# A four-layer graph network: sums added and scaled in PSUM banks, stepped one-hots, other DMA pieces, unrolled gathers

### What does this kernel compute?

```python
x = ln(x + L0(x))   # two GCN convolutions: relu(segment_sum((h @ W)[src] * dis[src]*dis[dst], dst) + b), with self loops
x = ln(x + L1(x))   # 10 steps: h = 0.9 * segment_sum((h*nsrc)[src], dst) * ndst + 0.1 * h0
x = ln(x + L2(x))   # 3 layers: m = relu([x[dst], x[src], edge_attr] @ Wm + b); x = relu([x, segment_sum(m)] @ Wu + b)
x = ln(x + L3(x))   # attention: softmax over the edges of one dst, weighted sum, x @ W_out.T + b_out
```

### What does the change do?

Six things are done. (1) In `gcn1` and `gcn2` the sum of gathered and self part is made by two matmuls into one bank, and the row factor, the relu and the next factor are applied in that bank; the scan of `gcn1` and that of `appnp_end` read the bank. `gcn1` copies the bank to SBUF for the store. (2) `appnp_end` adds its state by a second matmul, with a scaled copy of `center`. (3) `gcn2` spreads its totals by a maximum, without the masking operation before it. (4) In the counting stage half of the 256-wide comparisons become ScalarE signs and the other half steps; the counts are then differenced by a few matmuls. (5) The pieces of the node table and of the copy of `x` are cut in multiples of 16 rows or 64 partitions. (6) The propagation passes' gathers are unrolled and read their indices from the resident list, without a load of them; in all gathers the padded block takes 16 rows in place of 128.

```diff
+FEW = 16
+def rows_of(n):
+    return FEW if n >= FULL else P
...
-                    pieces = [(0, part) for part in range(4)] + [(1, part) for part in range(2)]
+                    pieces = [[(0, P, i * quarter, quarter)] for i in range(4)] + \
+                             [[(P, 64, i * 2 * quarter, 2 * quarter)] for i in range(2)]
+                    pieces[0].append((P + 64, HI - P - 64, 0, LO))
...
-                    XR = N_NODES // (2 * HT)
+                    XR = N_NODES // (2 * HT) // 16 * 16
...
+                            nc.scalar.activation(oh[:, c % UNR, 1, LO:LO + 2 * P], ramp[:, 0:2 * P], ACT.Sign,
+                                                 bias=less[:, 1, bass.DynSlice(t * (2 * HC) + c, 1)]
+                                                 ).then_inc(S["stepped"], 1)
...
-                                nc.vector.tensor_scalar(oh[:, n % UNR, k, LO:LO + 2 * P], ramp[:, 0:2 * P],
-                                                        hi[:, k, bass.DynSlice(col, 1)], None,
-                                                        ALU.is_equal).then_inc(S["onehot"], 1)
+                                if not by_scalar(n, k):      # k == 1 goes to ScalarE
+                                    last = nc.vector.tensor_scalar(oh[:, n % UNR, k, LO:LO + 2 * P], ramp[:, 0:2 * P],
+                                                                   hi[:, k, bass.DynSlice(col, 1)], 2.0, ALU.is_gt, ALU.mult)
+                                last.then_inc(S["onehot"], 1)
...
# appnp_pass
-                            hold(sp, (S["scaled"], freed2(t, u, 1)))
-                            sp.dma_start(I[:, u, :], idx_src_gl[:, bass.DynSlice((2 * t + u) * 2 * QJ, 2 * QJ)]
-                                         ).then_inc(S["idx"][u], 16)
-                    with pool.Fori(0, NS // 2) as t:
+                    for t in range(NS // 2):
-                            hold(pool, (S["idx"][u], t * 16 + 16), (S["scaled"], freed2(t, u, 1)))
+                            hold(pool, (S["scaled"], freed2(t, u, 1)))
-                                    out=G[:, u, q, :], out_offset=None, in_=tin[:, :],
-                                    in_offset=bass.IndirectOffsetOnAxis(ap=I[:, u, q:q + 1], axis=0),
+                                    out=G[0:r, u, q, :], out_offset=None, in_=tin[:, :],
+                                    in_offset=bass.IndirectOffsetOnAxis(ap=idx_src_gl[0:r, c + q:c + q + 1], axis=0),
...
# node_pass, TensorE
-                            mm("mm", psM, [(W1b[:], at(Y))], ["u"], ["read"])
+                            mm("mm", psM, [(W1b[:], at(X)), (W1b[:], at(AG))], ["v0", "agg_d", "agg_s"], ["read"])
-                            mm("mm", psM, [(W2b[:], at(Y))], ["u"], ["read"])
+                            mm("mm", psM, [(W2b[:], at(X)), (W2b[:], at(AG))], ["agg_d", "agg_s"], ["read"], ["state"])
-                                mm("cent", psM, [(center[:], at(Y))], ["y"], ["read"] if kind == "appnp_end" else [])
+                                    mm("cent", psM, [(grown[:], at(X)), (center[:], at(Y))], ["u1"], ["read"], ["state"])
# ScalarE
-                            ac("relu", at(H), bank(psM), ACT.Relu, B1, ["mm"], ["v"])
+                            ac("relu", bank(psM), bank(psM), ACT.Relu, B1, ["u"])
+                            for u, h in units:
+                                hold(act, (S["v"], md(t, u, h)), (S["xkept"][u], kept_at(t)))
+                                nc.scalar.copy(XO[:, u, cols(h)], psM[u][h][:]).then_inc(S["kept_v"], 1)
-                            ac("relu", at(H), bank(psM), ACT.Relu, B2, ["mm"], ["b_flip", "scanned"])
+                            ac("relu", bank(psM), bank(psM), ACT.Relu, B2, ["u"])
-                            ac("msg", at(MG), bank(psT), ACT.Relu, BM + nxt, ["msg_mm"], ["scanned"])
+                            ac("msg", bank(psT), bank(psT), ACT.Relu, BM + nxt, ["msg_mm"])
# VectorE
-                            if i < len(units):
+                            if i < len(units) and kind != "gcn2":      # the masking of the totals
-                                    op0=ALU.mult, op1=ALU.add).then_inc(S["agg_d"], 1)
+                                    op0=ALU.mult, op1=ALU.max if kind == "gcn2" else ALU.add).then_inc(S["agg_d"], 1)
-                            for one in units:
-                                ve("u1", tt(at(Y), at(AG), at(X), ALU.add),
-                                   ["agg_d", "agg_s"] + (["v0"] if kind == "gcn1" else []), [], ["state"], us=[one])
-                                ve("u", tt(at(Y), at(Y), at(R), ALU.mult), ["u1"], [], ["row"], us=[one])
+                            ve("u", tt(bank(psM), bank(psM), at(R), ALU.mult), ["mm"], [], ["row"])
-                                ve("y", stt(at(Y), at(X), 1.0 + ALPHA, at(Y), ALU.mult, ALU.add), ["u1"], [], ["state"],
-                                   us=[one])
-                            ve("v", tt(at(XO), at(H), at(R), ALU.mult), ["relu"], [], [], "xkept")
+                            ve("v", tt(bank(psM), bank(psM), at(R), ALU.mult), ["relu"])
-                            ve("y", stt(at(Y), at(XS), 2.0, at(H), ALU.mult, ALU.add), ["relu"], [], ["skipped"])
+                            ve("y", stt(at(Y), at(XS), 2.0, bank(psM), ALU.mult, ALU.add), ["relu"], ["var"], ["skipped"])
-                            data, need = (at(XO, wide), "v") if kind in ("first", "gcn1") else (at(MG, wide), "msg")
+                            data, need = {"gcn1": ((lambda u, h: psM[u][h][wide, :]), "kept_v"),
+                                          "appnp_end": ((lambda u, h: psT[u][h][wide, :]), "msg"),
+                                          }.get(kind, (at(MG, wide) if MG is not None else None, "msg"))
```

More of the change, by code:

```diff
@@ L283, in edge_view @@
             return r[:, bass.DynSlice(2 * t + u, 1), :, :].rearrange("p s h j -> p (s h) j")
-        UNR = 4
+        UNR = 5
         HT, HC = 20, 10
@@ L290, in build @@
         AW = D + EDGE_DIM
-        with stage(["onehot", "counted", "flipped", "flip_read", "chain"],
+        with stage(["onehot", "stepped", "counted", "flipped", "flip_read", "chain"],
                    ["got", "attr"], ["kept", "attr_kept", "xcopied"]) as (block, S, sbt, pst):
@@ L295, in build @@
             lo_i, hi_i = sbt("lo_i", [P, 2, NQ], i32), sbt("hi_i", [P, 2, NQ], i32)
-            lo, hi = sbt("lo", [P, 2, NQ]), sbt("hi", [P, 2, NQ])
+            lo, hi, less = sbt("lo", [P, 2, NQ]), sbt("hi", [P, 2, NQ]), sbt("less", [P, 2, NQ])
             ramp_i, ramp = sbt("ramp_i", [P, LO], i32), sbt("ramp", [P, LO], f16)
@@ L319, in build, with by_scalar, steps_by @@
             nothing = sbt("nothing", [P, HALF], f16)
+            step_up, step_on = sbt("step_up", [P, P]), sbt("step_on", [P, P])
+            assert (2 * HC) % UNR == 0
+            def by_scalar(c, k):
+                return k == 1
+            def steps_by(c, k):
+                return c + 1
             with ExitStack() as s2:
@@ L366, in _ @@
                     early = HT + 2
-                    pieces = [(0, part) for part in range(4)] + [(1, part) for part in range(2)]
-                    assert 2 * (NS // 2 - early) == len(pieces)
+                    quarter = LO // 4
+                    pieces = [[(0, P, i * quarter, quarter)] for i in range(4)] + \
+                             [[(P, 64, i * 2 * quarter, 2 * quarter)] for i in range(2)]
+                    pieces[0].append((P + 64, HI - P - 64, 0, LO))
+                    assert 2 * (NS // 2 - early) == len(pieces) and HI > P + 64
                     with sp.Fori(1, early) as t:
@@ L375, in _ @@
                     sp.wait_ge(roots, 1)
-                    for i, (b, part) in enumerate(pieces):
+                    for i, piece in enumerate(pieces):
                         loads_of(early + i // 2, i % 2)
[L378 to L382, removed]
+                        for r0, parts, l0, width in piece:
+                            b, p0 = r0 // P, r0 % P
+                            sp.dma_start(node_table[r0 * LO:(r0 + parts) * LO, 0:NF]
+                                         .rearrange("(p l) f -> p l f", l=LO)[:, l0:l0 + width, :],
+                                         ntab[p0:p0 + parts, b * LO + l0:b * LO + l0 + width, :]).then_inc(stored, 16)
                     sp.wait_ge(rows_ok, 1)
@@ L385, in _ @@
                     sp.dma_start(rows["ndst_d"][:, :], degs[:, 1, :]).then_inc(stored, 16)
-                    sp.wait_ge(stored, 160)
+                    sp.wait_ge(stored, 16 * (len(pieces) + 5))
                     sp.wait_ge(src_listed, 16)
@@ L445, in _ @@
                             flip(t, u)
+                    pe.wait_ge(drawn, 3)
+                    pe.wait_ge(steps_out, 4)
+                    for k in range(2):
+                        for b in range(2):
+                            last = nc.tensor.matmul(psH[k][b][:], step_up[:], sq[:, k, b * LO:(b + 1) * LO],
```

(115 more changed lines are left out.)

52 lines of the change are left out of this document (38 added, 14 removed).

### Where does the old version spend its time?

How to read it: one execution, slowest core, us unless ns; L and a number is a source line. 1 busy time by engine, 2 the same in 40 slices (tenths; PEclk the granted TensorE clock), 3 DMA queues, 4 the chain that set the end, 5 groups by cost and what they waited for, 6 DMA issues and landing times. The chain is left out here.

```text
span 10767.3 us, 159812 instructions
## 1 busy us (share of the span) xinstructions
PE 7161.3 (67%) x25980; PEld 4427.5 (41%) x25980; DVE 6045.1 (56%) x9500; ACT 3874.9 (36%) x7917; POOL 7297.4 (68%) x7207
## 2 busy tenths in 40 slices
PE   6813244566676767676767676753677888877798
PEld 2412222334454545454544444542333434323476
DVE  7813388788544544454445444543676444455698
ACT  0111122355333333333333333320454434355566
POOL 5747688666676767676767676767665767665466
PEclk9955566677776766676667676765788999999765
DMA  6665677777322222222222222233776777667532
GB/s 98 114 58 120 122 213 219 206 235 231 93 77 71 77 70 77 71 76 70 76 71 76 71 76 71 76 90 89 191 213 194 225 205 226 212 218 228 169 120 86
DMA packets 1211863, 1421.30 MB, mean 132 GB/s; under 512 B 595524, under 2 KB 842674, under 8 KB 1211631
## 3 DMA queue, kind: packets, MB, share of 16 engines
q1 hardware_dynamic: 706735, 934.43, 30.0%
q0 software_dynamic: 230208, 233.91, 11.6%
q10 hardware_dynamic: 274800, 251.76, 7.8%
HBM read 889.95 MB, written 560.78 MB: 135 GB/s over the span
## 5 line engine op out<-in xcount | busy, mean ns | idle before, releaser
L845 POOL DMA_INDIRECT G<-tab,I x3600 | 3450.2, 958 | 1365.1 <-issue 1074.4
L878 DVE TENSOR_TENSOR_SCAN ST<-K,ST,psT 64x512 f32<-64x512 bf16 x900 | 1143.9, 1271 | 565.2 <-PE psT L927 505.1
L927 PE MATMUL psT<-ident,M 128*64 128x128 f32 x3600 | 782.9, 376 | 838.9 <-issue 753.2
L1231 POOL DMA_INDIRECT G<-tab,idx_src_gl x800 | 974.2, 1218 | 371.2 <-issue 246.5
L1631 POOL DMA_INDIRECT G<-tab,idx_src_gf x800 | 785.1, 981 | 461.4 <-issue 247.6
L927 PEld LDWEIGHTS psT<-ident,M 128*64 128x64 f32 x3600 | 518.1, 151 | 1078.6 <-issue 986.0
L860 DVE TENSOR_TENSOR M<-G,a_src 128x256 f32<-128x256 f32 x900 | 358.4, 425 | 834.6 <-DMA G<-tab,I 819.8
L1819 DVE TENSOR_TENSOR_SCAN ST<-KW,ST,psG 64x512 f32<-64x512 bf16 (+1 forms) x300 | 384.7, 1282 | 614.6 <-ACT psG L1744 562.9
L934 PEld LDWEIGHTS psB<-ident,ST 64*128 64x128 f32 x3600 | 497.8, 210 | 439.0 <-issue 439.0
L934 PE MATMUL psB<-ident,ST 64*128 64x64 f32 x3600 | 637.9, 311 | 56.6 <-issue 56.6
L1231 POOL DMA_INDIRECT G<-tab,idx_src_gf x400 | 471.1, 1178 | 251.4 <-PE psT L1267 130.7
(11 more groups left out here) (274 smaller groups left out, 16776.6 us busy)
## 6 DMA issues: line engine op xcount, KB each, us to landing
tab<-SR ACTq DMA_DIRECT2D x550, 256.0 KB
X<-state_X SPq DMA_DIRECT2D x199, 512.0 KB, 3.5
TOT<-totT SPq DMA_DIRECT2D x300, 256.0 KB, 5.4
state_X<-XO SPq DMA_DIRECT2D x150, 512.0 KB
K<-maskF SPq DMA_DIRECT2D x450, 128.0 KB, 2.9
G<-tab,I POOLq DMA_INDIRECT x3600
tab<-SR SPq DMA_DIRECT2D x200, 256.0 KB
XS<-state_X SPq DMA_DIRECT2D x100, 512.0 KB
```

The costliest lines, as they stand in the source:

```text
L845: nc.gpsimd.indirect_dma_start(out=G[:, u, q, :], out_offset=None, in_=tin[:, :], in_offset=bass.IndirectOffsetOnAxis(ap=I[:, u, q:q + 1], ...
L878: nc.vector.tensor_tensor_scan(out=ST[:, u, h * HALF:(h + 1) * HALF], data0=K[:, u, h * HALF:(h + 1) * HALF], data1=psT[h][0:D, :], initia ...
L927: last = nc.tensor.transpose(psT[h][0:D, :].rearrange("f (p j) -> f j p", j=QJ)[:, j, :], M[:, h * QJ + j, :], ident[:])
L1231: nc.gpsimd.indirect_dma_start(out=G[:, u, q, D:P], out_offset=None, in_=tab[tab_in][:, :], in_offset=bass.IndirectOffsetOnAxis(ap=idx_all ...
```

### How long did it take before?

| what | value |
| --- | --- |
| time, median of 3 | 10773.78 us (10773.02 to 10795.57) |
| profiled execution | 10769.02 us, span 10767.3 us |
| mean granted TensorE clock | 0.731 of full |
| busy of the span | PE 67%, PEld 41%, DVE 56%, ACT 36%, POOL 68% |
| counting stage | begins by 56 us, ends near 754 us |
| gather of x[src] | 754 to 1300 us |
| gcn1 | 1300 to 1993 us |
| gcn2 | 1993 to about 2700 us |
| nine propagation passes | about 2700 to 7556 us |
| appnp_end | 7556 to about 8260 us |
| update, update, attend, finish | about 8260 to the end |

### What happened to the run time?

Change in run time: -0.69%.

The changed kernel takes 10709.31 us (median of 4 runs, 10706.31 to 10718.49), beside 10781.37 us for the kernel before (4 runs): a ratio of 0.9931 with a 95% interval of 0.9916 to 0.9946. It is 72 us faster, where 310 had been forecast; the range began at 10350 and ended at 10610. The profiled execution took 10708.62 us, its span is 10706.9 us, 60 us shorter than the one before; the table adds up to these 60.

A forecast was written before the change was run, and what follows sets the result against it. The kernel was taken as a chain of stages, summed by stage: 100 us off counting, 50 gcn1, 75 gcn2, 20 appnp_end, 50 propagation, 15 other gathers; 310 off gives 10464, predicted as 10460 us, range 10350 to 10610.

The forecast's parts named there:

- the additions that VectorE loses in gcn1, gcn2 and appnp_end: One addition of 684 ns less per unit on VectorE; gains taken: 50 us in gcn1, 75 in gcn2, 20 in appnp_end.
- the matmul that replaces each of them: One more matmul per unit on TensorE, busy 287 us in gcn1 and 456 in gcn2; no cost was given.
- The gathers: gcn1, paced by GpSimd's gathers as much as by VectorE, gains only if these quicken when VectorE is less busy: 50 us.
- gcn2 without the masking: gcn2: VectorE loses additions and maskings of 668 ns, 135 us of work; its chain of steps shortens, 75 us gained.
- The counting stage: Its end is the node table; two slow pieces of 68 partitions cut to 64 save about 40 us each; 100 in all.
- the lighter counting: Counting stage: VectorE's lighter counting adds a little to the pieces' gain, making 100 us off the stage.
- Propagation: Nine passes paced by GpSimd's 3600 gathers of 958 ns, nearly all issue time that stays; 50 us off.
- the index load: Propagation: 224.5 us of waits put down to it, most of that the stage change itself; 25 us off.
- the short padded block: Propagation: together with the 25 us from the index load it makes 50 us off for nine passes.
- The slower end that the forecast named: Propagation: unrolled stream of 3600 gathers stalls about 2 us per 16 for instructions, 450 us more, 10910; slower given 0.04.

### Why was the prediction wrong: the added matmul stood in the chain?

- **Main cause.** The forecast counted as gain the additions that VectorE loses in gcn1, gcn2 and appnp_end, and put the matmul that replaces each of them at nothing, because TensorE was busy only 287 us of gcn1's 690 and 456 of the first 690 of gcn2. That step failed: 145 us less were forecast for the three passes, and they became 127 longer. In each iteration every step is done for four units before the next step starts; in gcn2 and appnp_end no engine is full, and the time of an iteration is the length of that chain. There the added matmul stands in the chain: 0.86 us per unit at the full clock, 1.84 at half. The addition that it replaced takes 0.7 us, and it ran beside TensorE's transposes and matmuls. With the additions alone put back on VectorE the kernel took 10527.19 us instead of 10709.31, gcn1, gcn2 and appnp_end 34, 86 and 74 us less. With the matmul alone issued twice in the kernel before (one run), the three took 24.0, 44.8 and 76.9 us more, although VectorE kept all its work; the change, with what else it gained there, had made them 15.0, 40.3 and 71.2 longer.
- **The size of the matmul.** The forecast gave the matmul no price at all. The rows of the profile after give a mean per instruction, such as 837 ns for the 200 matmuls of gcn1's self part, and the count, 200 for 100 units, says that each fp32 product of 512 columns is two of them. The Trainium skill's page "FP8 and Floating Point Precision", section "TensorE Precision Notes", says that true FP32 takes 4 passes through the array; 4 times 512 columns at 2.4 GHz, one column a cycle, would be 0.85 us, an estimate from that page. The trace agrees: 0.86 us from start to start at clock 1.00.
- **The clock.** At the head of an appnp_end iteration after the change TensorE has idled 5.42 us (in all nine between 7600 and 7870 us), and in the one read closely its first 3.3 us of matmuls run at a granted clock of 0.50 (1.2 GHz), where one product takes 1.84 us. The work was moved to the place in the iteration where TensorE is slowest.
- **The gathers.** The forecast said that gcn1 gains only if its gathers quicken when VectorE does less. After the change they took 1186 ns in place of 1341; but GpSimd then waited for the transposes, and the pass grew by 15 us. With the additions back and the row factors ahead of the matmul, but the bank still used behind it, gcn1 takes 661.2 us, 32 less than before, not the 50 forecast. There the gathers take 1267 ns although VectorE works as much per gather as before (1.40 us), so less work of VectorE is not what they need; which of the operations moved into the bank quickens them was not tried apart.
- **gcn2 without the masking.** 135 us of VectorE's work, additions and maskings, were counted, and 75 us of gain. With additions and row factors as before, gcn2 takes 721.3 us, 43 less than before. TensorE's wait for VectorE in each iteration is 1.70 us shorter there (2.46 for 4.16), which over 25 iterations is these 43 us: the masking stood in the chain, and leaving it out gives 1.70 us of its four times 0.67 back; the additions did not, and leaving them out is worth next to nothing.
- **The counting stage: right.** 100 us were forecast, 111 came. The stage ended with the writing of the node table, whose last two pieces had 68 partitions; cut to 64 in the kernel before (one run), they alone brought 72.4 us of the 80 counted for them, so the lighter counting brought about 39 where 20 were left for it. The Trainium skill's page "DMA: Bandwidth & Descriptors", section "Why a DMA increments its semaphore by 16 and not by 1", says that a DMA runs on the largest number of engines up to 16 that divides the slowest dimension of both its sides; by that, 68 partitions go to 4 engines and 64 to 16, and a piece of 68 would take 16/4 times 68/64, 4.25 times as long, an estimate from that page. The trace goes the same way, without counting engines: the waits behind the two pieces went from 59.69 and 50.80 us to 12.80 and 11.83, 4.7 and 4.3 times less, and the queue that carries the pieces took 41.2% of the 16 engines' time while the two long ones drained before (640 to 735 us), and 90.3% among the pieces after (560 to 625 us).
- **Propagation: right.** 50 us were forecast, half from the index load and half from the short padded block; 54.1 came, 6.0 per pass. At the pass change near 3200 us GpSimd waits 16.85 us where it waited 22.73, 5.9 less: about 2 of them lie between the barrier and the first gather, where the index load was, and about 4 between the last gather and the barrier. The padded block's gathers take 0.84 us each instead of 0.94. Whether the padded block is what shortens the end of the pass was not tried alone. The slower end that the forecast named, a stall of about 2 us per 16 unrolled gathers, did not come: gaps of 1.9 to 2.1 us stand about 143 us apart both before (2904, 3047 and 3191 us) and after (2840, 2983 and 3126 us), and issue time between the 3600 gathers is 1065.5 us, 1074.4 before.
- **Put together.** By the profiles the three passes missed the forecast by 272 us and all other stages were 22 us better than forecast. With the added matmuls out and the factors back ahead of the matmul the kernel takes 10512.8 us. That lies within the range forecast for the change, but not for the reasons given: without any addition taken from VectorE, gcn1, gcn2 and appnp_end gain 32, 43 and 5 us of the 145, and the counting stage and the propagation passes make up for part of the rest. Of the 272 us, 194 go with the added matmuls, and the other 78 are gain that did not come without them either. The step that turned 310 us into 72 is the price of the matmul.
- **Open.** attend is 13.9 us shorter after the change, though only its padded gathers and a wait at its start were touched. GpSimd's waits for the transposes in it are 131.7 us instead of 145.8, about as much; why they are shorter stays open.

### What carries over to other kernels?

Where no engine is full, an operation costs what it adds to the chain of steps from one iteration to the next, not what its engine has to spare: read an iteration's timeline and ask which engine the next step waits for, then price the move there. Count how many instructions one product makes before reading its mean (two in fp32 here), and price it at the clock that the trace grants at that place. No run here shows a place where letting TensorE add pays; that it would where the chain waits for VectorE's addition is argued, not measured.

### What did the runs show of the hardware beyond what was expected?

- A second fp32 product of 512 columns into the same bank costs as much as the first: 0.86 us from start to start at clock 1.00. Right after an idle time of 5.42 us, at clock 0.50, a product took 1.84 us.
- VectorE's 512-element fp32 operation in place in a bank takes 700 ns, the one between SBUF tiles 684 ns: the bank makes it hardly slower.
- GpSimd's gathers take different times in different stages: 1341 ns each in gcn1 before, 956 in the propagation passes after. In the propagation passes one of 16 rows takes 0.84 us and one of 128 rows 0.94, so the rows hardly count.
